# DLRM tower: VectorE turns the later tiles' chunks by 32x32 blocks, from one gathered table; four hot groups move into the last tile

## Chip, cores and metric

One core of a Trainium2 chip runs the kernel. The metric is the device time of one execution in microseconds (us); lower is better.

## What is computed

A recommender's tower for a batch of 2048 samples: 40 embedding tables are looked up, every pair of fields interacts through its own 32x32 matrix, and a three-layer MLP follows on the 780 interactions and 16 dense features.

```python
e = stack([tbl_f[ids[:, f]] for f in range(40)], axis=1)      # (2048, 40, 32), f32
I, J = triu_indices(40, k=1)                                  # 780 pairs
z = einsum('bke,kef,bkf->bk', e[:, I], W, e[:, J])            # (2048, 780)
h = concatenate([z, dense_ctx], axis=1)                       # (2048, 796)
h = maximum(h @ W_top1 + b_top1, 0)                           # 512
h = maximum(h @ W_top2 + b_top2, 0)                           # 256
y = h @ W_top3                                                # (2048, 1)
```

## The kernel before

**Layout.** The batch is cut into 4 tiles of 512 samples. The 40 fields are put in an order and cut into 10 chunks of 4. For a tile, a chunk's embeddings stand transposed in SBUF as 128 partitions (4 fields x 32 dimensions) by 512 samples, in f32; `et(n, c)` names them. Chunks 0 to 2 are hot: their tables have 1000 or 1250 rows. Chunks 3 to 9 are cold, with tables of 1250 to 125000 rows; their `et` has two buffers, `et_even` and `et_odd`, by the tile's parity.

**Hot chunks** are looked up on TensorE. For each of the 8 or 10 blocks of 128 rows, VectorE (or, where `on_act` says so, ScalarE) compares the ids with the row numbers (L552, L472 and L475) into a one-hot tile, and TensorE multiplies it with the table in three bf16 pieces (L603). All 12 hot look-ups (3 chunks x 4 tiles) are done in the first stage, from 7.8 to 198 us. The one-hot tiles have 6 slots, and both comparing engines work 5 ahead.

**Cold chunks** are gathered by GpSimd (L451): 16 indirect DMAs for a chunk, one for each of 4 fields and 4 blocks of 128 samples, with a sample on each partition, into one of 6 slots of `rows`. Then TensorE turns them ("turn", L660): four transposes of 128x128 into the PSUM bank `aux_ps`, and ScalarE copies the bank to `et` (L506). A slot is gathered into again once its turn is done.

**Groups.** A tile's pairs form 50 groups, 4 hot (hot fields alone) and 46 cold, of 4 units each (some of 3). For a group TensorE multiplies 4 left fields with their matrices (`transform`: L626 for whole units, L631 for mixed ones) into `t_ps`, which has 3 slots of 2 banks; VectorE multiplies with the right fields (`products`, two instructions, L566); two groups later TensorE sums over the 32 dimensions (`sum_products`, L647) into `z_ps`, and ScalarE takes a finished block of z out (L479).

**Order.** `work()` writes one list, `PLAN`, and every engine walks it in order. The list is a row of steps; each step is a group's transform, the sums of the group two before, and then whatever is hung on it. First come the 26 look-ups of tile 0, then 62 steps of the first stage (`first_tile`): all hot groups of the four tiles and the cold ones of tile 0, with the look-ups of tiles 1 to 3 and 8 turns beside them; the hot groups of tile 3 are its last four, steps 58 to 61, and the turn of (tile 1, chunk 3) hangs on step 58. Then 46 steps for each of tiles 1, 2 and 3 (`steps_of`), with turns at steps 0, 1, 9, 17, 25 and 33, and the next tile's first at 42. The other steps carry slices of the previous tile's MLP: 28 of hid1 (L668), 8 of hid2 (L675), each four column tiles into `aux_ps`, and 2 of "out" (L690). One step has nothing. At the end stands the MLP of tile 3 alone (L680, L684, L690). So, counted from 0, groups 0 to 61 are the first stage's, and tiles 1, 2 and 3 begin with groups 62, 108 and 154.

A turn waits on TensorE for the chunk's gathers; `products` on VectorE waits for `et` and for the transform; `transform` waits for `et` and for a free slot of `t_ps`, freed by VectorE's products.

Of the kernel before, what the change touches and what calls it, by code (L numbers as in the profile page):

```python
# [88 lines left out]
ONEHOT_SLOTS = 6  # L89
# [71 lines left out]


def steps_of(n):

    steps = [[] for _ in range(NC)]
    for k, c in TURN_AT.items():
        steps[k].append(("turn", n, c, 0))
    if n + 1 < TILES:
        steps[NEXT_TURN_AT].append(("turn", n + 1, HOT, 0))
    for m, first in enumerate(HID1_FROM):  # L170
        for t in range(Z_BLOCKS):
            steps[first + t].append(("hid1", n - 1, m, t))
    for m, first in enumerate(HID2_FROM):
        for t in range(HID1 // P):
            steps[first + t].append(("hid2", n - 1, m, t))
    for t in range(HID2 // P):
        steps[OUT_FROM + t].append(("out", n - 1, 0, t))
    return steps
# [45 lines left out]
def constants():  # L224
# [4 lines left out]
    return {"ident": np.eye(P, dtype=np.float32), "pick": pick}  # L229


def lay_out(inputs):
# [26 lines left out]
    out = {"ids": np.ascontiguousarray(ids.reshape(TILES * BT, P, FIELDS).transpose(1, 0, 2)), "hot_ids": np.ascontiguousarray(ids[:, list(HOT_FIELDS)].T.astype(np.int16)),  # L259
# [9 lines left out]
def dlrm_tower_kernel(nc, x, out):  # L269
# [3 lines left out]
    with ctx:  # L273
# [60 lines left out]
        dense_loaded = sem("dense_loaded")  # L334
# [120 lines left out]

        @block.scalar
        def _(act):
# [19 lines left out]
            def take_z(n, b, g):  # L477
                act.wait_ge(prod_used, g + 1)
                nc.scalar.activation(z_place(n, b), z_ps[:, :], ACT.Copy).then_inc(z_taken, 1)  # L479
                if b == 0:  # L480
# [3 lines left out]
                                  ).then_inc(dense_loaded, 16)  # L484

            ahead = ONEHOT_SLOTS - 1
            for kind, n, c, k in PLAN:
                if kind == "hot":
                    j = HOT_STEP[n, c, k] + ahead
# [257 lines left out]
```

## Time and profile before

| | us |
|---|---|
| median of 3 runs | 664.91 (662.94 to 666.89) |
| the profiled execution | 664.16 |
| its span, first to last instruction | 662.4 |

| engine | busy us | share of the span |
|---|---|---|
| TensorE (PE) | 635.5 | 96% |
| VectorE (DVE) | 519.0 | 78% |
| GpSimd (POOL) | 432.7 | 65% |
| ScalarE (ACT) | 152.3 | 23% |

TensorE's matmuls overlap, so its busy time is not time at its peak. GpSimd's busy time leaves out the 0.30 us between two of its DMAs. The page gives busy shares by slices of the span, TensorE's granted clock, the chain of work that ended last, and groups of instructions by line; the timelines give single instructions.

### The profile page before, as it was taken

How to read it: one execution, taken by the hardware profiler on the slowest of the kernel's cores; microseconds unless marked ns; L12 is line 12 of the kernel's file. 1: busy time of each engine (PE TensorE's matmuls, PEld its weight loads, DVE VectorE, ACT ScalarE, POOL GpSimd, SP SyncE). 2: the span in 40 equal slices, each digit the busy share in tenths (PEclk: the TensorE clock that was granted, in tenths of full speed). 3: DMA queues.
4: the chain of work that ended last, by engine and by line, in shares of the span. 5: the costliest groups of instructions: out<-in, count | busy, mean ns of one | idle time of the engine just before them, and what ended most of it. 6: DMA issues, size and time to landing. Idle time of an engine off the chain costs nothing.

```text
span 662.4 us, 14061 instructions
## 1 busy us (share of the span) xinstructions
PE 635.5 (96%) x6248; PEld 186.1 (28%) x6248; DVE 519.0 (78%) x490; ACT 152.3 (23%) x185; POOL 432.7 (65%) x452
## 2 busy tenths in 40 slices
PE   4899999999999999999999999999959999999998
PEld 1333333333332222222222222222212222222243
DVE  6998999999989877887887778878855878887700
ACT  1047676775821100110111001101100100110101
POOL 4777777777777777777777777777777777600000
PEclk9899999999999999999999999999988999999999
DMA  8932222100104100000000010011000000000000
GB/s 237 319 66 48 46 48 46 15 14 15 15 15 157 16 15 15 14 14 14 15 15 14 14 16 14 14 14 15 14 14 14 15 15 14 13 1 1 2 1 0
DMA packets 24349, 22.59 MB, mean 34 GB/s; under 512 B 8208, under 2 KB 22688, under 8 KB 24160
## 3 DMA queue, kind: packets, MB, share of 16 engines
q0 software_dynamic: 14336, 7.37, 7.5%
q1 hardware_dynamic: 9536, 13.83, 7.0%
q8 instruction: 49, 0.80, 0.5%
q10 hardware_dynamic: 416, 0.49, 0.3%
q14 instruction: 12, 0.10, 0.1%
HBM read 21.65 MB, written 0.01 MB: 33 GB/s over the span
## 4 chain that ended last, share of the span: by engine, by line
POOL 56%; PE 24%; issue 18%; DMA 1%; ACT 0%; ACTq 0%; POOLq 0%
POOL rows L451 56%; PE z_ps L647 7%; PE t_ps L626 6%; PE t_ps L680 4%; PE aux_ps L668 4%; PE t_ps L631 1%; PE t_ps L684 1%; PE aux_ps L675 1%; DMA ids_all<-in_ids 1%; PE aux_ps L660 1%; DMA rows<-in_tbl,ids_all 0%; PE aux_ps L690 0%; ACT h L530 0%; ACTq L460 0%; ACT y L534 0%
## 5 line engine op out<-in xcount | busy, mean ns | idle before, releaser
L451 POOL DMA_INDIRECT rows<-in_tbl,ids_all x448 | 432.5, 965 | 143.4 <-issue 136.2
L566 DVE TENSOR_TENSOR prod<-t_ps,et_odd 128x1024 f32<-128x1024 f32 x180 | 208.6, 1202 | 58.0 <-PE t_ps L626 42.6
L566 DVE TENSOR_TENSOR prod<-t_ps,et_even 128x1024 f32<-128x1024 f32 x180 | 208.3, 1200 | 37.0 <-PE t_ps L626 31.2
L647 PE MATMUL z_ps<-prod,pick_sb 128*32 128x512 f32 x1560 | 213.4, 606 | 0.0
L626 PE MATMUL t_ps<-et_hot,w 32*128 32x512 f32 x704 | 102.4, 640 | 0.7 <-ACT et_even L506 0.7
L647 PEld LDWEIGHTS z_ps<-prod,pick_sb 128*32 128x32 f32 x1560 | 31.7, 108 | 155.5 <-DVE prod L566 120.5
L511 ACT ACTIVATE h<-aux_ps,b 128x512 f32<-128x512 f32 x12 | 8.2, 688 | 240.4 <-PE aux_ps L668 240.4
L552 DVE TENSOR_SCALAR onehot<-ids,numbers_raw 128x2048 bf16<-128x2048 int16 (+1 forms) x82 | 56.0, 726 | 0.8 <-DMA ids<-in_hot_ids 0.8
L603 PE MATMUL aux_ps<-onehot,numbers_raw 128*32 128x512 bf16 x392 | 45.3, 394 | 11.3 <-DVE onehot L552 11.3
L472 ACT ACTIVATE onehot<-ids,numbers_raw 128x1024 bf16<-128x1024 int16 x44 | 50.2, 1140 | 25.4 <-PE aux_ps L603 24.5
L668 PE MATMUL aux_ps<-z_even,w 128*32 128x512 f32 x384 | 55.0, 592 | 0.0
L566 DVE TENSOR_TENSOR prod<-t_ps,et_hot 128x1024 f32<-128x1024 f32 (+1 forms) x40 | 42.7, 1111 | 7.1 <-PE t_ps L631 5.6
L475 ACT ACTIVATE onehot<-onehot 128x1024 bf16<-128x1024 bf16 x44 | 46.5, 1057 | 1.4
L626 PEld LDWEIGHTS t_ps<-et_hot,w 32*128 32x128 f32 x704 | 28.7, 182 | 60.4 <-DVE prod L566 33.7
L603 PE MATMUL aux_ps<-onehot,low 128*32 128x512 bf16 x392 | 45.1, 392 | 0.0
L603 PE MATMUL aux_ps<-onehot,rest 128*32 128x512 bf16 x392 | 44.9, 390 | 0.0
L626 PE MATMUL t_ps<-et_even,w 32*128 32x512 f32 x288 | 43.0, 640 | 0.0
L626 PE MATMUL t_ps<-et_odd,w 32*128 32x512 f32 x288 | 41.5, 640 | 0.0
L660 PE MATMUL aux_ps<-ident_sb,rows 128*128 128x128 f32 x112 | 18.7, 291 | 11.7 <-DMA rows<-in_tbl,ids_all 11.1
L668 PE MATMUL aux_ps<-z_odd,w 128*32 128x512 f32 x192 | 27.5, 592 | 0.0
L675 PE MATMUL aux_ps<-h,w 128*32 128x512 f32 x192 | 25.0, 592 | 0.0
L603 PEld LDWEIGHTS aux_ps<-onehot,numbers_raw 128*32 128x32 bf16 x392 | 13.1, 99 | 35.0 <-issue 21.2
(42 smaller groups left out, 284.4 us busy)
## 6 DMA issues: line engine op xcount, KB each, us to landing
rows<-in_tbl,ids_all POOLq DMA_INDIRECT x448, 2.4
ids<-in_hot_ids SPq DMA_DIRECT2D x12, 512.0 KB, 6.1
w<-in_w SPq DMA_DIRECT2D x1, 1792.0 KB
w<-in_pairs SPq DMA_DIRECT2D x2, 576.0 KB, 10.8
w<-in_pairs SPq DMA_DIRECT2D x2, 448.0 KB, 9.4
numbers_raw<-in_hot SPq DMA_DIRECT2D x1, 640.0 KB, 9.1
w<-in_pairs SPq DMA_DIRECT2D x2, 320.0 KB, 8.1
numbers_raw<-in_hot SPq DMA_DIRECT2D x1, 512.0 KB, 7.5
```

The source lines that it names most:

```text
L451: nc.gpsimd.indirect_dma_start(rows[:, q % ROW_SLOTS, b, s * DIM:(s + 1) * DIM], None, x[f"tbl_{field}"], bass.IndirectOffsetOnAxis(ap=ids ...
L472: nc.scalar.activation(to, ids16[:, u % IDS_SLOTS, fields, :], ACT.Abs, bias=minus_row_number[:, k:k + 1]).then_inc(distance_made, 1)
L475: nc.scalar.activation(to, to, ACT.Relu, bias=1.0, scale=-1.0).then_inc(onehot_made_act, 1)
L552: nc.vector.tensor_scalar(onehot[:, j % ONEHOT_SLOTS, first:PER, :], ids16[:, u % IDS_SLOTS, first:PER, :], row_number[:, k:k + 1], None, ...
L566: nc.vector.tensor_tensor(prod[:, g % PROD_SLOTS, 2 * half:2 * half + size, :], ps[:, 0:size, :], et(n, right).unsqueeze(1).to_broadcast([ ...
L603: last = nc.tensor.matmul(aux_ps[s * DIM:(s + 1) * DIM, :], piece[part][:, BLOCKS_BEFORE[c] + k, s, :], onehot[:, j % ONEHOT_SLOTS, s, :], ...
L626: last = nc.tensor.matmul(to, w[rows_a, W_AT[right, m], :], et(n, m)[rows_a, :], start=True, stop=True, tile_position=(a * DIM, 0))
L647: last = nc.tensor.matmul(z_ps[col * DIM:(col + 1) * DIM, :], pick[:, slot, :], prod[:, g % PROD_SLOTS, u, :], start=(g == column[0]), sto ...
L660: last = nc.tensor.transpose(aux_ps[:, b * P:(b + 1) * P], rows[:, q % ROW_SLOTS, b, :], ident[:, :])
L668: last = nc.tensor.matmul(aux_ps[q * DIM:(q + 1) * DIM, :], w1[:, t, at], z_place(n, t), start=(t == 0), stop=(t == Z_BLOCKS - 1), tile_po ...
L675: last = nc.tensor.matmul(aux_ps[q * DIM:(q + 1) * DIM, :], w2[:, t, at], h1[:, t, :], start=(t == 0), stop=(t == HID1 // P - 1), tile_pos ...
L680: return nc.tensor.matmul(last_bank(m), w1[:, t, m * P:(m + 1) * P], z_place(TILES - 1, t), start=(t == 0), stop=(t == Z_BLOCKS - 1))
```

## The change

- The 21 turns of tiles 1 to 3 leave TensorE and ScalarE. VectorE makes each with one `transpose` of 128x512 that turns each 32x32 block by itself, straight from `rows` to `et` ("block"). It waits for the gathers, and from tile 2 on for the products that read the buffer two tiles before. TensorE and VectorE wait for `turned` before they use such a chunk.
- For this to give the same layout, a gather of tiles 1 to 3 brings rows of four fields at once: partitions 32s to 32s+31 take the rows of 32 samples in field s of the chunk. All cold tables are joined to one for it, and the row is the id plus the number of rows before its table. VectorE adds these up (`find_rows`, 7 instructions of 128x48) after group 24's products. There are 16 gathers of 128 rows for a chunk, as before. Tile 0 keeps its gathers and its turns on TensorE.
- The hot groups of tile 3 go from the end of the first stage to the last tile, behind its first 8 cold groups: the first stage has 58 steps, the last tile 50.
- The turns stand at other steps: (1, 3) and (1, 4) at steps 52 and 56 of the first stage; chunks 5 to 9 at steps 6, 12, 17, 25 and 33 of tiles 1 and 2 and at 9, 15, 22, 29 and 37 of tile 3; the next tile's chunks 3 and 4 at steps 41 and 45. The MLP's slices move one step back, to 3 to 9, 11 to 17, 19 to 25, 27 to 33, 35 to 42, 44 and 45. Steps 0, 1, 2, 10, 18, 26, 34 and 43 carry none, nor do 46 to 49 of the last tile.
- One-hot tiles have 9 slots; ScalarE compares 8 ahead, VectorE 5 as before. ScalarE makes 27 of the 104 compares and not 22: three of tile 0, and six of tile 1 where it made four.
- Each tile's dense features have a semaphore of their own. The DMAs of the later tiles' ids (3 of 80 KB) become one of 172 KB and a small one.

```diff
-ONEHOT_SLOTS = 6
+ONEHOT_SLOTS = 9
+AHEAD_DVE, AHEAD_ACT = 5, ONEHOT_SLOTS - 1
...
-    return hot[0] + blocks[0] + hot[1] + blocks[1] + blocks[2] + blocks[3] + hot[2] + blocks[4] + blocks[5] + hot[3]
+    return hot[0] + blocks[0] + hot[1] + blocks[1] + blocks[2] + blocks[3] + hot[2] + blocks[4] + blocks[5]
+
+def later_tile(n):
+
+    return COLD_GROUPS if n < TILES - 1 else COLD_GROUPS[:Z_SLOTS] + HOT_GROUPS + COLD_GROUPS[Z_SLOTS:]
...
-FIRST_TURN_AT = {0: (0, 3), 7: (0, 4), 12: (0, 5), 19: (0, 6), 26: (0, 7), 33: (0, 8), 40: (0, 9), 58: (1, 3)}
+FIRST_TURN_AT = {0: (0, 3), 7: (0, 4), 12: (0, 5), 19: (0, 6), 26: (0, 7), 33: (0, 8), 40: (0, 9)}
+ROWS_FOUND_AT = 24
+FIRST_BLOCK_TURN_AT = {52: (1, 3), 56: (1, 4)}
...
-    return (n == 1 and c > 0 and k in (2, 6)) or (n >= 2 and k in (1, 4, 7))
-TURN_AT = {0: 4, 1: 5, 9: 6, 17: 7, 25: 8, 33: 9}
-NEXT_TURN_AT = 42
-HID1_FROM = (2, 10, 18, 26)
-HID2_FROM = (34, 38)
-OUT_FROM = 43
+    few = {(0, 1): (3,), (0, 2): (1, 5), (1, 0): (1, 5), (1, 1): (2, 6), (1, 2): (2, 6)}
+    return k in (few.get((n, c), ()) if n < 2 else (1, 4, 7))
+TURN_AT = {n: {5: 6, 6: 12, 7: 17, 8: 25, 9: 33} if n < TILES - 1 else {5: 9, 6: 15, 7: 22, 8: 29, 9: 37}
+           for n in range(1, TILES)}
+NEXT_TURN_AT = {3: 41, 4: 45}
+LAYERS = {("hid1", 0): (3, (1,) * 7), ("hid1", 1): (11, (1,) * 7), ("hid1", 2): (19, (1,) * 7),
+          ("hid1", 3): (27, (1,) * 7), ("hid2", 0): (35, (1,) * 4), ("hid2", 1): (39, (1,) * 4),
+          ("out", 0): (44, (1, 1))}
...
+            pool.wait_ge(rows_known, COLD)
+            for n in range(1, TILES):
                 for c in range(HOT, CHUNKS):
                     q = turns_to(n, c) - 1
+                    await_slot(q)
+                    for j in range(BLOCKS):
+                        at = (n - 1) * BLOCKS + j
+                        b, first = j // PER, j % PER * DIM
+                        nc.gpsimd.indirect_dma_start(
+                            rows[:, q % ROW_SLOTS, b, first:first + DIM], None, x["tables"],
+                            bass.IndirectOffsetOnAxis(ap=row_of[:, c - HOT, at:at + 1], axis=0),
+                        ).then_inc(gathered[q % ROW_SLOTS], 16)
...
+            def block_turn(n, c):
+                q = turns_to(n, c) - 1
+                dve.wait_ge(gathered[q % ROW_SLOTS], GATHERS * (q // ROW_SLOTS + 1))
+                if n >= 2:
+
+                    dve.wait_ge(prod_made, PAIRS_BEFORE[groups_to(n - 2)])
+                nc.vector.transpose(et(n, c), rows[:, q % ROW_SLOTS].rearrange("p b d -> p (b d)")).then_inc(turned, 1)
+
+            def find_rows():
+                dve.wait_ge(cold_ids_loaded, 32)
+                for c in range(COLD):
+                    nc.vector.tensor_scalar(row_of[:, c, :], cold_ids[:, c, :], base[:, c:c + 1], None,
+                                            ALU.add).then_inc(rows_known, 1)
```

## Rows read from the trace of the kernel before

**Rows 1.** The page's 40 slices: TensorE's busy tenths and granted clock.

```profile
PE   4899999999999999999999999999959999999998
...
PEclk9899999999999999999999999999988999999999
```

**Rows 2.** The page's chain that ended last, by engine.

```profile
POOL 56%; PE 24%; issue 18%; DMA 1%; ACT 0%; ACTq 0%; POOLq 0%
```

**Rows 3.** The gathers' tile `rows`: duration in ns (min/median/max), first and last start.

```profile
L451 POOL DMA_INDIRECT rows<-in_tbl,ids_all x448: 940/944/1492, 7.6 to 575.4; - x150
...
DMA to landing us min/median/max: 2.2/2.4/3.3
```

**Rows 4.** TensorE's timeline: start, us, engine, line, operation, count, [idle before <-releaser].

```profile
358.00 0.63 PE L660 MATMUL aux_ps<-ident_sb,rows 128*128 128x128 f32 x4 [1.55 <-DMA rows<-in_tbl,ids_all]
...
404.19 0.66 PE L660 MATMUL aux_ps<-ident_sb,rows 128*128 128x128 f32 x4
...
404.77 1.14 PE L626 MATMUL t_ps<-et_even,w 32*128 32x512 f32 x8
...
488.23 1.06 PE L647 MATMUL z_ps<-prod,pick_sb 128*32 128x512 f32 x6
498.10 1.09 PE L660 MATMUL aux_ps<-ident_sb,rows 128*128 128x128 f32 x4 [8.81 <-DMA rows<-in_tbl,ids_all]
```

**Rows 5.** VectorE's timeline, its products; neighbours without a gap are merged.

```profile
199.57 11.02 DVE L566 TENSOR_TENSOR prod<-t_ps,et_even 128x1024 f32<-128x1024 f32 x10 [0.36 <-PE t_ps L626]
...
211.06 2.36 DVE L566 TENSOR_TENSOR prod<-t_ps,et_hot 128x1024 f32<-128x1024 f32 x2 [0.47 <-PE t_ps L631]
...
220.83 2.35 DVE L566 TENSOR_TENSOR prod<-t_ps,et_odd 128x1024 f32<-128x1024 f32 x2
...
352.43 2.36 DVE L566 TENSOR_TENSOR prod<-t_ps,et_even 128x1024 f32<-128x1024 f32 x2 [0.22 <-PE t_ps L626]
355.58 2.36 DVE L566 TENSOR_TENSOR prod<-t_ps,et_even 128x1024 f32<-128x1024 f32 x2 [0.80 <-PE t_ps L626]
359.85 2.36 DVE L566 TENSOR_TENSOR prod<-t_ps,et_even 128x1024 f32<-128x1024 f32 x2 [1.90 <-PE t_ps L631]
...
403.39 2.36 DVE L566 TENSOR_TENSOR prod<-t_ps,et_even 128x1024 f32<-128x1024 f32 x2 [0.57 <-PE t_ps L626]
...
406.05 2.36 DVE L566 TENSOR_TENSOR prod<-t_ps,et_even 128x1024 f32<-128x1024 f32 x2 [0.30 <-PE t_ps L626]
...
408.97 2.36 DVE L566 TENSOR_TENSOR prod<-t_ps,et_even 128x1024 f32<-128x1024 f32 x2 [0.57 <-PE t_ps L626]
...
488.43 2.35 DVE L566 TENSOR_TENSOR prod<-t_ps,et_odd 128x1024 f32<-128x1024 f32 x2 [0.80 <-PE t_ps L626]
501.28 2.36 DVE L566 TENSOR_TENSOR prod<-t_ps,et_odd 128x1024 f32<-128x1024 f32 x2 [10.49 <-PE t_ps L631]
...
507.62 2.36 DVE L566 TENSOR_TENSOR prod<-t_ps,et_odd 128x1024 f32<-128x1024 f32 x2 [0.71 <-PE t_ps L626]
...
617.66 4.62 DVE L566 TENSOR_TENSOR prod<-t_ps,et_odd 128x1024 f32<-128x1024 f32 x4 [0.57 <-PE t_ps L626]
622.51 4.12 DVE L566 TENSOR_TENSOR prod<-t_ps,et_odd 128x1024 f32<-128x1024 f32 x4 [0.23 <-PE t_ps L631]
```

**Rows 6.** GpSimd's timeline: a gather beside compares, and tile 3's chunk 4's last.

```profile
41.41 1.34 POOL L451 DMA_INDIRECT rows<-in_tbl,ids_all  x1 [0.30 <-issue]
...
475.51 0.94 POOL L451 DMA_INDIRECT rows<-in_tbl,ids_all  x1 [0.30 <-issue]
```

**Rows 7.** Groups by shape: line, engine, shapes, count | busy us, mean ns | idle before.

```profile
L552 DVE TENSOR_SCALAR onehot<-ids,numbers_raw 128x2048 bf16<-128x2048 int16 x74 | 53.3, 762 | 0.8 <-DMA ids<-in_hot_ids 0.8
...
L552 DVE TENSOR_SCALAR onehot<-ids,numbers_raw 128x512 bf16<-128x512 int16 x8 | 3.0, 394 | 0.0
...
L540 DVE TENSOR_TENSOR rest<-numbers_raw 128x512 f32<-128x512 f32 x2 | 1.4, 683 | 4.7 <-DMA numbers_raw<-in_hot 4.7
```

**Rows 8.** GpSimd by windows: stretch, length, busy us (count), TensorE's clock, DMA share, GB/s.

```profile
50.00:75.00 25.00, 19.27 (x19) 1.00 0.31 58
```

More of the change, by code:

```diff
@@ L147, in beside_first_tile @@
         steps[k].append(("turn", n, c, 0))
+    for k, (n, c) in FIRST_BLOCK_TURN_AT.items():
+        steps[k].append(("block", n, c, 0))
     return steps
 def on_act(n, c, k):
-    return (n == 1 and c > 0 and k in (2, 6)) or (n >= 2 and k in (1, 4, 7))
-TURN_AT = {0: 4, 1: 5, 9: 6, 17: 7, 25: 8, 33: 9}
-NEXT_TURN_AT = 42
-HID1_FROM = (2, 10, 18, 26)
-HID2_FROM = (34, 38)
-OUT_FROM = 43
+    few = {(0, 1): (3,), (0, 2): (1, 5), (1, 0): (1, 5), (1, 1): (2, 6), (1, 2): (2, 6)}
[6 more added lines that the diff above has]
+          ("out", 0): (44, (1, 1))}
 def steps_of(n):
-    steps = [[] for _ in range(NC)]
-    for k, c in TURN_AT.items():
-        steps[k].append(("turn", n, c, 0))
+    steps = [[] for _ in later_tile(n)]
+    for c, k in TURN_AT[n].items():
+        steps[k].append(("block", n, c, 0))
     if n + 1 < TILES:
[L169 to L177, printed above, removed]
+        for c, k in NEXT_TURN_AT.items():
+            steps[k].append(("block", n + 1, c, 0))
+    for (kind, m), (first, counts) in LAYERS.items():
+        done = 0
+        for k, many in enumerate(counts):
+            steps[first + k] += [(kind, n - 1, m, done + x) for x in range(many)]
+            done += many
     return steps
@@ L193 @@
 JOB = {job: x for x, job in enumerate(JOBS)}
+BLOCK_TURN = {(n, c): x for x, (n, c) in enumerate((n, c) for kind, n, c, _ in PLAN if kind == "block")}
 FILLS = {job: x + 1 for x, job in enumerate(j for j in JOBS if j[0] != "hot")}
@@ L264, in lay_out @@
            "b2": np.ascontiguousarray(np.asarray(inputs["b_top2"]).reshape(-1, P).T)}
+    cold_ids = ids[:, list(FIELD[HOT * PER:])].reshape(TILES, BLOCKS, DIM, COLD, PER)[1:].transpose(4, 2, 3, 0, 1)
+    out["cold_ids"] = np.ascontiguousarray(cold_ids).reshape(P, COLD, -1)
+    out["tables"] = np.concatenate([np.asarray(inputs[f"tbl_{f}"]) for f in FIELD[HOT * PER:]])
     out |= {f"tbl_{f}": np.ascontiguousarray(inputs[f"tbl_{f}"]) for f in FIELD[HOT * PER:]}
@@ L326, in dlrm_tower_kernel @@
         aux_ps = pb("aux_ps", [P, TB])
-        ids_loaded = [sem(f"ids_loaded{n}") for n in range(TILES)]
+        ids_loaded = sem("ids_loaded")
+        cold_ids_loaded = sem("cold_ids_loaded")
+        rows_known = sem("rows_known")
+        turned = sem("turned")
         first_loaded = [sem(f"first_loaded{x}") for x in range(2)]
@@ L333, in dlrm_tower_kernel @@
         ident_loaded = sem("ident_loaded")
[L334 removed]
+        dense_loaded = [sem(f"dense_loaded{n}") for n in range(TILES)]
         w_loaded = {c: sem(f"w_loaded{c}") for c in range(1, CHUNKS)}
@@ L359, in et, with await_chunk @@
             return (et_odd if n % 2 else et_even)[c - HOT][:, :]
+        def await_chunk(engine, n, c):
+            if n > 0 and c >= HOT:
+                engine.wait_ge(turned, BLOCK_TURN[n, c] + 1)
+            else:
+                engine.wait_ge(aux_taken, made_by(n, c))
         def made_by(n, c):
@@ L495, in _ @@
                         take_z(*Z_LAST[n], n)
-                elif kind == "t" or not ends_job(kind, n, c, k):
+                elif kind in ("t", "block") or not ends_job(kind, n, c, k):
                     continue
```

84 lines of the change are left out of this document (49 added, 35 removed).

## The prediction

> **What bounds the kernel now.** I read the page first. TensorE has work in every slice but one, and its clock is whole except in two slices near the end [rows 1]; yet the chain that ended last runs for 56% of the span over GpSimd's gather line and for another 18% over the gaps between its instructions, and for 24% over TensorE [rows 2]. The reader is to see two things that take turns. Most of the time TensorE (with VectorE close behind) sets the pace; but the gathers form an unbroken chain of their own from 7.6 to 575.4 us [rows 3], and where a chunk's turn comes up before the chunk has landed, everything stands. TensorE's timeline shows where: it waits 8.81 us for the gathers of chunk 5 of tile 3. Its last sums before that start at 488.23, the turn at 498.10, and the turn's matmuls take 1.09 us where a turn at full clock takes 0.63 to 0.66 [rows 4], so the clock had fallen to its lower level and costs something after the wait too. A smaller wait, 1.55 us, is that for chunk 5 of tile 2, turned at 358.00 [rows 4].
>
> VectorE's products are the best clock of the loop, one pair of instructions per group. Their starts give three prices of a step [rows 5]: **2.92** with a slice of hid1 or hid2 in it (406.05 to 408.97), **2.66** with a turn (403.39 to 406.05), **2.30** with nothing (199.57 opens a run of ten products, five groups, and the next starts at 211.06: 11.49/5). In the first two TensorE is the limit: the products last 2.36 us and VectorE idles 0.57 and 0.30. In the third VectorE is, at some 2.36 of work less a small overlap. A step with a slice of "out" I take at 2.5: 617.66 to 622.51 is one empty step and one such, 4.85 - 2.30 [rows 5]. Check: 36 x 2.92 + 7 x 2.66 + 2.30 + 2 x 2.5 = 131.0 for a tile; tile 1 took 352.43 - 220.83 = 131.6 [rows 5].
>
> **The gathers, which the change does not shorten.** Before and after, a chunk is 16 gathers of 128 rows, and none of them waits for its slot: chunk follows chunk at 16 x 1.249 = 20.0 us (0.94 busy and 0.30 between) [rows 3, 6]. In the new order every slot is free over 80 us before GpSimd asks for it; the row numbers are made at group 24 of the 58 that end by 211 us, and GpSimd needs them only after tile 0's gathers, at 575.4 - 21 x 20.0 = 155. So I keep its times: the last issue of tile 3's chunk 9 at 575.4, landing 2.4 later [rows 3]; going back by 20.0 a chunk, the landings are 477.9 for (tile 3, chunk 4) (the row at 475.51 [rows 6] + 2.4), 497.9 for (3,5), 577.8 for (3,9), 398.0 for (2,7), 378.0 for (2,6), 358.0 for (2,5), which is where the old kernel's turn of that chunk stood waiting [rows 4], 338.1 for (2,4).
>
> **Part 1, turns from TensorE to VectorE.** TensorE loses 21 turns of 4 transposes and ScalarE 21 copies; ScalarE is mostly idle and gives nothing. An isolated turn step becomes an empty one: 2.66 - 2.30 = 0.36, x21 = 7.6 us less. It is not the whole 0.58 that a turn occupies TensorE (404.19 to 404.77 [rows 4]), because VectorE is the limit of an empty step. VectorE gets 21 block transposes of 128x512 in 4 bytes, which no row shows. Bounds: 0.39 (its compare of 128x512 [rows 7]) and 1.2 (a product of 128x1024, half of a pair [rows 5]); nearest is its 128x512 subtraction of SBUF operands, same size and type, 0.68 [rows 7], and I take 0.7. Of the 21, 17 stand in steps with a hid slice, where VectorE idles 0.57: 0.13 over, made up in the next step, as three product buffers let TensorE go on; price 0. What is queued behind a transposition on VectorE is the next group's products, and TensorE waits for these. Four lie open, (1,3) and (1,4) in the VectorE-bound steps 52 and 56, and (2,4) and (3,4) in the last step of a tile: +0.7 each.
>
> First what the trace shows: 128x512 costs VectorE 0.68 us in one pass over two 4-byte inputs [rows 7]. The Trainium skill, VectorE: DVE Perf Modes, "The three transpose paths", gives 311 ns for 128x128 in bf16; an estimate from that page, four such, would be 1.24 us, the upper bound above, and by it the sum would be that of rival A.
>
> **Part 2, four hot groups of tile 3 go from steps 58 to 61 to the last tile.** They take 220.83 - 211.06 = 9.8 us with one turn [rows 5]. Their work is not saved. It now stands behind the gathers that stall the end, so tiles 1 to 3 begin 10 us earlier and meet the gathers earlier.
>
> **Part 3, five compares from VectorE to ScalarE, more one-hot slots.** At most 5 x 0.76 = 3.8 us of VectorE's time [rows 7], at least nothing, as TensorE is busy beside it; I take 1.5. It counts only up to the first wait for a gather. The seven small additions at group 24 take at most 7 x 0.39 = 2.7 us, cost at least nothing, and vanish in the same wait.
>
> **The schedule.** Tile 1 begins at 211.06 - 1.5 + 1.4 = 211.0. A tile now has 36 hid steps, 8 empty and 2 out: 105.1 + 18.4 + 5.0 + 0.7 = 129.2, so tile 2 begins at 340.2. All of tile 1's turns find their chunks landed (the closest, chunk 7 at step 17, by about 2 us). In tile 2, chunk 5 at step 6 comes at 358.2, just right. Chunk 6 at step 12: 340.2 + 32.5 (steps 0 to 11) + 2.36 (its products) = 375.1, landing 378.0: VectorE waits 2.9. Chunk 7 at step 17: 340.2 + 2.5 (of that wait, as TensorE does 0.4 of work in it) + 47.1 + 2.36 = 392.2 against 398.0: waits 5.8. Behind it 10 us of earlier gains and losses are forgotten. Step 18 begins at 398.7; step 45's transposition is reached 78.3 later, 477.0, and (3,4) lands at 477.9: waits 0.9. Tile 3 begins at 477.9 + 0.7 = 478.6. Its other turns (steps 9, 15, 22, 29, 37) come 5 to 7.5 us after the landings: step 37 at 478.6 + 103.7 + 2.36 = 584.7 against 577.8. Its steps 0 to 47 are 36 hid, 10 empty, 2 out: 133.1, so its step 48 begins at 611.7. In the old trace the same step (the last run of four products) begins at 622.51 and 39.9 us follow [rows 5]. Span: 611.7 + 39.9 = **651.6**.
>
> The other way, by differences: 662.4 - 7.6 (turns) + 2.8 (open transposes) - 1.5 (compares) - 12.0 (old waits: 501.28 - 488.43 - 2.92 = 9.9, two slow steps after it 507.62 - 501.28 - 5.84 = 0.5, tile 2's 359.85 - 355.58 - 2.66 = 1.6 [rows 5]) + 9.0 (new waits, 9.6 less what TensorE does in them) = 653.1. I take 652.2. The profiled execution took 664.16 for its span of 662.4, so 654.0; it lies 0.75 below the median of the runs, so the two agree closely enough that I add nothing.
>
> **Rivals.** *A, the transposition is long* (1.22): 3.58 in a hid step, 0.66 over. Behind the last wait lie six of them: +0.5 for (3,4) and at most 5 x 0.66 = 3.3: up to 658. For it: no row shows the operation. Against: 0.68 for the same size.
>
> *B, GpSimd is held up by VectorE's transposes.* Between 50 and 75 us, with compares on VectorE, a gather takes 19.27/19 = 1.01 us [rows 8] and single ones 1.34, against 0.94 beside products [rows 6]; so some VectorE work does hold it. 16 transposes stand before (3,4)'s last gather; at 0.1 to 0.4 each that is 2 to 6 us later for tile 3: 656 to 660. The Trainium skill, GPSIMD Engine Reference, "Key points", says that GpSimd contends with VectorE instructions in a 2-port mode or with two SBUF inputs; by that the products (one input in PSUM) are free, and the trace agrees (0.94 beside them), and the transposition holds GpSimd only if it takes such a mode.
>
> *C, slower: the new gathers cost more each.* Offsets now come from a computed column and the rows from one table of all cold fields. 256 new gathers stand before (3,4)'s landing, so 0.056 us more each (6%) puts the end 14.3 us later, at the upper edge of no change (668.3); beyond that it is slower. Against: the old ones take 940 ns at least and 944 in the median [rows 3], over tables of 1250 to 125000 rows.
>
> *D, the new waits cost the clock.* 8.8 us of idling halved it before; 1.55 us did not [rows 4]. The new ones leave TensorE idle about 2 and 4 us. A fall costs 1 to 2 us, and 0.9 of it is absorbed at (3,4): 655 to 656. *E, better:* an isolated empty step runs at TensorE's own 2.66 - 0.58 = 2.08, ten of them behind the last wait: 2.2 us less, 652.
>
> *F, the gain is not there:* the turns go, but only the place of the wait moves. That needs tile 3 to start at 486 or later, that is, a gather pace 3% slower; it is C at half strength, 661.6 to 668.
>
> **Chances.** Forecast with D and E (650.5 to 656.5): 0.68; A and B (656 to 661): 0.19; F: 0.07; C: 0.06. The likeliest is 654.0. A measurement of this kernel tells 0.5% (3.3 us) from no change, so faster means under 661.6 and slower over 668.3: 0.87, 0.07, 0.06. For 8 in 10 the range takes in A and most of B: 650.5 to 660.
>
> **What would show it.** The gathers' first row unchanged in pace (0.94, last issue near 575); transposes of 0.6 to 0.75 us; steps of 2.30 where turns stood; waits of VectorE for gathers near 375 to 378, 392 to 398 and 477, none in tile 3 after its start; full clock after 480; 39.9 us behind the last run of four products. It is wrong if the last gather moves, if transposes pass 0.9 us, or if the empty steps stay at 2.66.

## The result, and the profile after

The changed kernel takes 658.42 us in the median of 4 runs (656.58 to 658.96) against 664.65 of the kernel before (4 runs): ratio 0.990, 95% interval 0.9882 to 0.9917. Run again beside other kernels it took 657.38 (0.9876, 0.9856 to 0.9895). It is faster by about 1%, as forecast in sign and inside the range of 650.5 to 660, but 4.4 us slower than the 654.0 that was named. The profiled execution took 658.21 us for a span of 656.4.

The page of the changed kernel, the lines that answer to [rows 1] and [rows 2]:

```profile
PE   4679999999999999999999999999999999999998
...
PEclk9789999999999999999999999999999999999999
...
PE 93%; ACT 3%; DVE 2%; issue 2%; DMA 1%; ACTq 0%; DVEq 0%
```

The hole and the two slices of lower clock near the end are gone, and GpSimd has left the chain: 56% and 18% of "issue" before, now 93% TensorE. Something new is in it, 3% ScalarE, and slices 2 and 3, in the first stage, have lost what the later ones won: their busy digits are 6 and 7 and were 8 and 9, their clock digits 7 and 8 and were 8 and 9.

The tile `rows` of the changed kernel (median in the middle; first and last start), beside [rows 3]:

```profile
L507 POOL DMA_INDIRECT rows<-in_tables,row_of x336: 940/944/1327, 155.4 to 575.2; - x168
L494 POOL DMA_INDIRECT rows<-in_tbl,ids_all x112: 940/947/1764, 7.8 to 154.1; - x112
...
L628 DVE STREAM_TRANSPOSE et_odd<-rows x14: 699/701/704, 210.2 to 589.6; 128x512 f32<-128x512 f32 x14
L628 DVE STREAM_TRANSPOSE et_even<-rows x7: 700/702/702, 341.7 to 448.3; 128x512 f32<-128x512 f32 x7
```

The new gathers cost what the old ones did, and the last starts at 575.2 instead of 575.4. A block transposition takes 0.70 us.

VectorE's timeline of the changed kernel at the first group, the starts of tiles 1, 2 and 3, and near the end, beside [rows 5]:

```profile
38.90 2.35 DVE L618 TENSOR_TENSOR prod<-t_ps,et_hot 128x1024 f32<-128x1024 f32 x2 [3.15 <-PE t_ps L700]
45.02 1.82 DVE L618 TENSOR_TENSOR prod<-t_ps,et_hot 128x1024 f32<-128x1024 f32 x2 [3.76 <-PE t_ps L700]
...
222.26 2.34 DVE L618 TENSOR_TENSOR prod<-t_ps,et_odd 128x1024 f32<-128x1024 f32 x2
...
352.42 5.81 DVE L618 TENSOR_TENSOR prod<-t_ps,et_even 128x1024 f32<-128x1024 f32 x5
...
482.38 4.60 DVE L618 TENSOR_TENSOR prod<-t_ps,et_odd 128x1024 f32<-128x1024 f32 x4
...
578.91 4.62 DVE L618 TENSOR_TENSOR prod<-t_ps,et_odd 128x1024 f32<-128x1024 f32 x4 [0.56 <-PE t_ps L695]
584.37 2.36 DVE L618 TENSOR_TENSOR prod<-t_ps,et_odd 128x1024 f32<-128x1024 f32 x2 [0.85 <-PE t_ps L695]
587.30 2.36 DVE L618 TENSOR_TENSOR prod<-t_ps,et_odd 128x1024 f32<-128x1024 f32 x2 [0.57 <-PE t_ps L695]
...
609.67 11.02 DVE L618 TENSOR_TENSOR prod<-t_ps,et_odd 128x1024 f32<-128x1024 f32 x10 [0.21 <-PE t_ps L695]
```

The last row is the tile's last five groups, steps 45 to 49; step 48 begins at 616.56.

Where the 6.0 us of span (662.4 to 656.4) went, from such starts: up to tile 1's first products 1.4 more (222.26 against 220.83, though 9.8 us of hot groups had left: the first stage's 58 remaining steps end 11.2 later than before); tile 1 1.4 less (130.2 against 131.6); tile 2 2.9 less, 1.6 of it the old wait; tile 3 up to its last two groups 3.0 less (134.2 for 48 steps against 137.2 for 44 with the long wait); behind them 0.1 less. The transposes, which were to bring most, brought little, and the first stage took back what the moved groups had freed.

TensorE's timeline of the changed kernel shows where the first stage lost it (neighbours are merged):

```profile
15.14 0.40 PE L672 MATMUL aux_ps<-onehot,low 128*32 128x512 bf16 x4
18.64 0.45 PE L672 MATMUL aux_ps<-onehot,numbers_raw 128*32 128x512 bf16 x4 [3.11 <-ACT et_hot L555]
...
25.29 0.40 PE L672 MATMUL aux_ps<-onehot,low 128*32 128x512 bf16 x4
29.27 0.62 PE L672 MATMUL aux_ps<-onehot,numbers_raw 128*32 128x512 bf16 x4 [3.57 <-issue]
...
37.44 1.14 PE L700 MATMUL t_ps<-et_hot,w 32*32 32x512 f32 x32
42.29 0.66 PE L729 MATMUL aux_ps<-ident_sb,rows 128*128 128x128 f32 x4 [3.72 <-issue]
```

and ScalarE's timeline of the same kernel shows what stood before each:

```profile
24.33 1.13 ACT L528 ACTIVATE onehot<-ids,numbers_raw 128x1024 bf16<-128x1024 int16 x1
25.50 1.06 ACT L531 ACTIVATE onehot<-onehot 128x1024 bf16<-128x1024 bf16 x1
26.46 1.14 ACT L528 ACTIVATE onehot<-ids,numbers_raw 128x1024 bf16<-128x1024 int16 x1
27.62 1.06 ACT L531 ACTIVATE onehot<-onehot 128x1024 bf16<-128x1024 bf16 x1
28.59 0.58 ACT L555 ACTIVATE et_hot<-aux_ps 128x512 f32<-128x512 f32 x1
```

TensorE finishes chunk 1's look-up near 25.7 us and cannot begin chunk 2's until ScalarE has copied `aux_ps`. ScalarE works its list in order, and the compares for steps up to 8 ahead stand before the copy; each is two halves of some 2.2 us, and ScalarE reaches the copy at 28.59. The same happens three times, 3.1, 3.6 and 3.7 us.

### The profile page after: what moved, and what is told of

It reads as the page before. It is cut to its first block, busy times and chain, and to the rows that moved or that the text cites. A ratio compares the mean times of both kernels' runs of the same rounds, so it can differ in the third digit from the quotient of the medians.

```text
span 656.4 us, 13899 instructions
## 1 busy us (share of the span) xinstructions
PE 633.1 (96%) x6164; PEld 182.8 (28%) x6164; DVE 527.2 (80%) x513; ACT 161.0 (25%) x184; POOL 432.3 (66%) x452
## 4 chain that ended last, share of the span: by engine, by line
PE 93%; ACT 3%; DVE 2%; issue 2%; DMA 1%; ACTq 0%; DVEq 0%
PE z_ps L716 29%; PE t_ps L695 27%; PE aux_ps L737 11%; PE aux_ps L672 10%; PE t_ps L700 7%; PE t_ps L749 4%; PE aux_ps L744 3%; PE t_ps L753 1%; ACT onehot L528 1%; DVE prod L618 1%; DMA numbers_raw<-in_hot 1%; ACT onehot L531 1%; PE aux_ps L729 1%; PE aux_ps L759 0%; DVE onehot L604 0%
## 5 line engine op out<-in xcount | busy, mean ns | idle before, releaser
L507 POOL DMA_INDIRECT rows<-in_tables,row_of x336 | 318.6, 948 | 102.4 <-issue 102.1
L494 POOL DMA_INDIRECT rows<-in_tbl,ids_all x112 | 113.4, 1013 | 41.2 <-issue 33.8
L528 ACT ACTIVATE onehot<-ids,numbers_raw 128x1024 bf16<-128x1024 int16 x54 | 61.5, 1139 | 26.6 <-PE aux_ps L672 25.1
L531 ACT ACTIVATE onehot<-onehot 128x1024 bf16<-128x1024 bf16 x54 | 57.1, 1057 | 1.7
L604 DVE TENSOR_SCALAR onehot<-ids,numbers_raw 128x2048 bf16<-128x2048 int16 (+1 forms) x77 | 53.1, 727 | 4.0 <-PE aux_ps L672 4.0
L535 ACT ACTIVATE z_odd<-z_ps 128x512 f32<-128x512 f32 x12 | 7.2, 597 | 165.1 <-PE z_ps L716 165.1
L695 PE MATMUL t_ps<-et_even,w 32*128 32x512 f32 x288 | 45.4, 640 | 0.2 <-DVE prod L618 0.2
L695 PE MATMUL t_ps<-et_odd,w 32*128 32x512 f32 x288 | 44.4, 640 | 0.0
L535 ACT ACTIVATE z_even<-z_ps 128x512 f32<-128x512 f32 x12 | 7.2, 597 | 123.4 <-PE z_ps L716 123.4
```

Of the source, the lines that this page charges most:

```text
L494: nc.gpsimd.indirect_dma_start(rows[:, q % ROW_SLOTS, b, s * DIM:(s + 1) * DIM], None, x[f"tbl_{field}"], bass.IndirectOffsetOnAxis(ap=ids ...
L507: nc.gpsimd.indirect_dma_start(rows[:, q % ROW_SLOTS, b, first:first + DIM], None, x["tables"], bass.IndirectOffsetOnAxis(ap=row_of[:, c - ...
L528: nc.scalar.activation(to, ids16[:, u % IDS_SLOTS, fields, :], ACT.Abs, bias=minus_row_number[:, k:k + 1]).then_inc(distance_made, 1)
L531: nc.scalar.activation(to, to, ACT.Relu, bias=1.0, scale=-1.0).then_inc(onehot_made_act, 1)
L604: nc.vector.tensor_scalar(onehot[:, j % ONEHOT_SLOTS, first:PER, :], ids16[:, u % IDS_SLOTS, first:PER, :], row_number[:, k:k + 1], None, ...
L695: last = nc.tensor.matmul(to, w[rows_a, W_AT[right, m], :], et(n, m)[rows_a, :], start=True, stop=True, tile_position=(a * DIM, 0))
```

## Experiments

Theory: (1) the longer first stage is ScalarE's compares before its copies; (2) the gathers' chain is fixed, so what the first stage loses or gains shows only as far as no wait for a gather takes it up; (3) the moved hot groups give nothing by themselves; (4) a lone empty step costs more than one in a row. Rivals: the transposes or row additions lengthen the first stage; the moved groups are the gain; VectorE pays for each transposition.

### e1: ScalarE's compares as before

```diff
-    few = {(0, 1): (3,), (0, 2): (1, 5), (1, 0): (1, 5), (1, 1): (2, 6), (1, 2): (2, 6)}
-    return k in (few.get((n, c), ()) if n < 2 else (1, 4, 7))
+    return (n == 1 and c > 0 and k in (2, 6)) or (n >= 2 and k in (1, 4, 7))
```

> The changed kernel with ScalarE's compares chosen as before (22, none of tile 0 and none of tile 1's chunk 0), all else as changed. Theory: the changed kernel's first stage is 11 us longer because ScalarE works its list in order, so that its copy of a looked-up chunk out of aux_ps stands behind two or four 2.2 us compare halves, and TensorE waits 3.1, 3.6 and 3.7 us for the bank. It expects the first products near 33.7 us (38.90 in the changed kernel), the second group's near 36 (45.02), tile 1's first products at 213 (222.26), then waits for gathers that the changed kernel does not have: about 4.6 us at step 17 of tile 2 (chunk 7 lands near 398) and under 1 us at (3,4), tile 3's start at 478.5, and 654 us in all: of the 9 us only 4 come out. Rival: the first stage is longer through the transposes, the row additions or the new order of loads, and the compares are innocent: tile 1 starts at 220 to 222, no wait for gathers, 658.

657.5 us (654.71 to 657.89), ratio 0.9876 (0.9857 to 0.9896), where 654 was expected; the profiled execution is the shortest, 654.71 with a span of 652.9. VectorE's timeline:

```profile
34.22 2.34 DVE L617 TENSOR_TENSOR prod<-t_ps,et_hot 128x1024 f32<-128x1024 f32 x2
36.87 1.82 DVE L617 TENSOR_TENSOR prod<-t_ps,et_hot 128x1024 f32<-128x1024 f32 x2 [0.31 <-PE t_ps L699]
...
213.22 2.34 DVE L617 TENSOR_TENSOR prod<-t_ps,et_odd 128x1024 f32<-128x1024 f32 x2
...
390.98 2.35 DVE L617 TENSOR_TENSOR prod<-t_ps,et_even 128x1024 f32<-128x1024 f32 x2 [0.57 <-PE t_ps L694]
397.50 0.71 DVE L627 STREAM_TRANSPOSE et_even<-rows 128x512 f32<-128x512 f32 x1 [4.16 <-DMA rows<-in_tables,row_of]
398.13 4.58 DVE L617 TENSOR_TENSOR prod<-t_ps,et_even 128x1024 f32<-128x1024 f32 x4
405.20 2.36 DVE L617 TENSOR_TENSOR prod<-t_ps,et_even 128x1024 f32<-128x1024 f32 x2 [2.49 <-PE t_ps L694]
```

Tile 1 starts at 213.22, 9.0 us earlier, so the five compares made the longer stage (e1 keeps the nine slots and ScalarE's 8 ahead, which alone do no harm); of the 11.2 us some 2 are left for transposes, row additions and the rest. TensorE does wait at the same three places here too, but for shorter, and for others:

```profile
17.59 0.40 PE L671 MATMUL aux_ps<-onehot,numbers_raw 128*32 128x512 bf16 x4 [2.27 <-DVE onehot L603]
...
25.82 0.40 PE L671 MATMUL aux_ps<-onehot,numbers_raw 128*32 128x512 bf16 x4 [1.18 <-DVE onehot L603]
...
34.83 0.63 PE L728 MATMUL aux_ps<-ident_sb,rows 128*128 128x128 f32 x4 [1.25 <-DMA rows<-in_tbl,ids_all]
```

So of the 9.0 us, (3.11 + 3.57 + 3.72) - (2.27 + 1.18 + 1.25) = 5.7 are longer waits. The changed kernel also has three stretches of some 3 us at the lower clock there and e1 one (the last section has them); two more at half speed are an estimated 3 us, which is the rest. The forecast wait for chunk 7 of tile 2 is there, 4.16 us, and behind it the lower clock (the step from 400.37 to 405.20 is 4.83 us, where a lone empty step's follower takes 3.19). Tile 3 starts at 478.90, 3.5 us earlier. In the profile 3.5 of 9.0 us come out; in the medians (657.5 against 658.42 and 657.38) nothing that can be measured. So the cause of the longer stage is shown; that mending it alone makes the kernel faster is not. Why its other runs were 3 us longer than the profiled one no trace shows.

### e2: the compares and slots alone, on the kernel before

```diff
-ONEHOT_SLOTS = 6
+ONEHOT_SLOTS = 9
+AHEAD_DVE, AHEAD_ACT = 5, ONEHOT_SLOTS - 1
...
-    return (n == 1 and c > 0 and k in (2, 6)) or (n >= 2 and k in (1, 4, 7))
+    few = {(0, 1): (3,), (0, 2): (1, 5), (1, 0): (1, 5), (1, 1): (2, 6), (1, 2): (2, 6)}
+    return k in (few.get((n, c), ()) if n < 2 else (1, 4, 7))
```

> The kernel before with only the new choice of ScalarE's compares (27), 9 one-hot slots and ScalarE 8 ahead. Theory: the first stage grows by the same 9 to 10 us (first products near 39, tile 1's first products near 230 instead of 220.83), and the waits for gathers that stood at chunk 5 of tile 2 (1.6 us) and of tile 3 (8.8 us and a slow clock behind it) take it up: the time stays at 661 to 665. Rival (the loss of the first stage adds to the time as it is): 672 to 674. Rival (compares innocent): 664.7 with tile 1 still at 221.

663.72 us, ratio 0.9975 (0.9962 to 0.9989); the profiled execution, 660.98, is the shortest of ten. The first products come at 38.96, tile 1's at 229.48, 8.7 us later than before, and the kernel is not slower. TensorE's timeline at chunk 5 of tile 3, beside [rows 4]:

```profile
494.83 1.06 PE L647 MATMUL z_ps<-prod,pick_sb 128*32 128x512 f32 x6
496.58 0.63 PE L660 MATMUL aux_ps<-ident_sb,rows 128*128 128x128 f32 x4 [0.69 <-DMA rows<-in_tbl,ids_all]
```

8.7 us lost at the beginning are paid out of the waiting: of the 8.81 us 0.69 is left, and the 1.55 us at chunk 5 of tile 2 are gone; and since the clock does not fall behind so short a wait (0.63, not 1.09), a little is gained.

### e4: the hot groups alone, on the kernel before

```diff
-    return hot[0] + blocks[0] + hot[1] + blocks[1] + blocks[2] + blocks[3] + hot[2] + blocks[4] + blocks[5] + hot[3]
+    return hot[0] + blocks[0] + hot[1] + blocks[1] + blocks[2] + blocks[3] + hot[2] + blocks[4] + blocks[5]
+
+def later_tile(n):
+    return COLD_GROUPS if n < TILES - 1 else HOT_GROUPS + COLD_GROUPS
...
-        steps[k].append(("turn", n, c, 0))
+        steps[k + late].append(("turn", n, c, 0))
```

The last tile begins with its hot groups here, and the turn of (1, 3) stands at step 57.

> The kernel before with only the four hot groups of tile 3 moved, to the head of the last tile; turns on TensorE, each as far from its chunk's groups as before, (1,3) at step 57. Theory: work moved behind the gathers fills the wait at the end but opens one earlier. Tile 1 starts near 211, chunk 5 of tile 2 is reached near 347 and lands at 358, so TensorE waits some 10 us there; tile 3 starts at 485 as before, its hot groups cover the old wait, and 8.8 us less wait there is 9.2 us more work behind it: 661 to 664, no change. Rival: filling the wait at the end is what gives the changed kernel its gain: 655 to 658.

665.42 us, ratio 1.000 (0.9988 to 1.0011). TensorE's timeline at chunk 5 of tile 2:

```profile
350.38 1.06 PE L652 MATMUL z_ps<-prod,pick_sb 128*32 128x512 f32 x6
358.49 1.09 PE L665 MATMUL aux_ps<-ident_sb,rows 128*128 128x128 f32 x4 [7.05 <-DMA rows<-in_tbl,ids_all]
```

The wait has only moved from tile 3 to tile 2, with its lower clock. The time is 1.4 us above the expected range, as tile 1 too waited 2.42 us, for its chunk 5, had the lower clock behind it (granted 0.61 from 220.5 to 224), and took 134.8 us.

### e6: e1 with the hot groups back in the first stage

```diff
-    return hot[0] + blocks[0] + hot[1] + blocks[1] + blocks[2] + blocks[3] + hot[2] + blocks[4] + blocks[5]
+    return hot[0] + blocks[0] + hot[1] + blocks[1] + blocks[2] + blocks[3] + hot[2] + blocks[4] + blocks[5] + hot[3]
...
-TURN_AT = {n: {5: 6, 6: 12, 7: 17, 8: 25, 9: 33} if n < TILES - 1 else {5: 9, 6: 15, 7: 22, 8: 29, 9: 37}
+TURN_AT = {n: {5: 6, 6: 12, 7: 17, 8: 25, 9: 33}
```

> The first of these four (compares as before, transposes on VectorE) with the four hot groups of tile 3 back at the end of the first stage and the last tile with 46 steps and the turns of tiles 1 and 2. Theory: tile 1 starts near 222, tile 3 near 482.5, no wait for gathers before that; then about 5 us for chunk 7 of tile 3 at step 17 (reached 532.5, lands 537.8): 654, the same as with the groups moved, within 1.5 us. Rival: the move is worth the 9 us of the old wait: 661 or more here.

658.08 us, ratio 0.9887 (0.9867 to 0.9908), not to be told from e1, where 654 was expected; the spans are 655.8 and 652.9. VectorE waits 6.3 us for two gathers, the longest 5.9 for chunk 7 of tile 3, where 5 were expected. So the turns' move to VectorE and their later places together carry the change's gain, and the moved groups none that the medians show. The two are not told apart. Tile 1, which waits for no gather in either kernel, takes 129.65 us in e6 against 131.6 before, so the steps themselves give some 2 us a tile; the shorter waits might have been had with the turns left on TensorE at later steps, and no run tests that.

### e5: e1 with every second gather of tiles 1 to 3 left out

```diff
-                    for j in range(BLOCKS):
+                    for j in range(0, BLOCKS, 2):
```

and the waits count 8 gathers for such a chunk. So half of the later tiles' cold rows are never fetched: this kernel leaves out a part of the work and serves for its time alone.

> e1 (ScalarE's compares as before) with every second gather of tiles 1 to 3 left out, 8 of 16 for a chunk, so half of those tiles' cold embeddings are stale. Theory: e1 is held by gathers in tile 2 alone (VectorE waits 4.16 us for chunk 7 and the clock falls behind it). With the gathers ahead nothing is left of that: tile 1 at 213.2, tiles 1 and 2 at 130.1 each, tile 3 at 473.5, span 647.5, 649.5 us (ratio to before about 0.976). Rival (gathers cost time in themselves, or the steps do): as e1, 655 to 657.

648.73 us, ratio 0.9755 (0.9736 to 0.9775), the clock whole in the profile. Tile 1 starts at 212.50, tile 3 at 472.25, and VectorE waits for none of these gathers. Tile 1 takes 130.15 us, as in e1 (130.16), so twice the gathers cost the steps beside them nothing. The 648.73 us are what the steps cost without the gathers' chain: e1 leaves 8.8 us (657.5 - 648.7) to it in the medians, 6.6 in the spans.

### e7: the empty steps together

```diff
-LAYERS = {("hid1", 0): (3, (1,) * 7), ("hid1", 1): (11, (1,) * 7), ("hid1", 2): (19, (1,) * 7),
-          ("hid1", 3): (27, (1,) * 7), ("hid2", 0): (35, (1,) * 4), ("hid2", 1): (39, (1,) * 4),
+LAYERS = {("hid1", 0): (3, (1,) * 7), ("hid1", 1): (10, (1,) * 7), ("hid1", 2): (17, (1,) * 7),
+          ("hid1", 3): (24, (1,) * 7), ("hid2", 0): (31, (1,) * 4), ("hid2", 1): (35, (1,) * 4),
...
-NEXT_TURN_AT = {3: 41, 4: 45}
+NEXT_TURN_AT = {3: 37, 4: 45}
```

> The changed kernel with hid1 and hid2 on steps 3 to 38 without the empty steps 10, 18, 26 and 34, the empty ones together at 39 to 43, and (n+1, 3) turned at 37. Theory: an empty step alone between two hid steps costs 2.27 + 3.19 with its follower, 5.46, and in a row 2.30, so four lone ones cost 4 x (5.46 - 2.92 - 2.30) = 1.0 us a tile: span 653.4, 655.3 us. Rival (only the number of empty steps counts): 658.4 as the changed kernel.

655.32 us (654.89 to 655.58), ratio 0.9848 (0.9832 to 0.9864), 2.1 us below the unaltered changed kernel beside it; the span is 653.5, as expected, and tiles 1 and 2 take 129.3 and 129.1 us (starts 222.15, 351.40 and 480.45). The rows for it stand above: from 578.91 two groups run without a gap (a hid step's products and the lone empty step's), the next starts at 584.37, the one after at 587.30. 584.37 - 578.91 = 5.46 for the empty step and its follower, where a turn and its follower took 2.66 + 2.92 = 5.58 [rows 5]. So a lone turn taken off TensorE gave 0.12 us.

### e9: the changed kernel unaltered, beside e5, e7 and e8

> The changed kernel unaltered, for the comparison with the three others on one chip: 658.4 us, ratio 0.99.

657.38 us (656.59 to 658.54), ratio 0.9876 (0.9856 to 0.9895), span 656.7.

### e8 and e10: everything mended

e8 is e1 with e7's order and later turns:

```diff
-TURN_AT = {n: {5: 6, 6: 12, 7: 17, 8: 25, 9: 33} if n < TILES - 1 else {5: 9, 6: 15, 7: 22, 8: 29, 9: 37}
-           for n in range(1, TILES)}
-NEXT_TURN_AT = {3: 41, 4: 45}
+TURN_AT = {n: ({4: 2} if n > 1 else {}) | ({5: 6, 6: 12, 7: 18, 8: 26, 9: 34} if n < TILES - 1
+                                            else {5: 9, 6: 15, 7: 22, 8: 30, 9: 38})
+           for n in range(1, TILES)}
+NEXT_TURN_AT = {3: 37}
```

> ScalarE's compares as before, the empty steps together, and the turns that met late chunks moved: chunk 7 at step 18 of tiles 1 and 2, chunk 4 of tiles 2 and 3 at step 2 of their own tile, chunks 8 and 9 one step later. Theory: tile 1 at 213.2, tile 2 at 342.4, one wait of some 2.5 us for chunk 7 of tile 2 (landing 398), tile 3 at 473.6, then 133.1 to its step 48 and 39.8 behind: span 646.5, 648.3 us, ratio to before 0.974. Rival (gathers bind as in e1, whatever the steps): 653 to 657.

655.99 us (653.78 to 656.17), ratio 0.9854 (0.9836 to 0.9872): 7.7 us more than expected. VectorE's timeline names the larger cause; beside it there is a wait of 1.69 us for chunk 7 of tile 2:

```profile
449.75 2.36 DVE L618 TENSOR_TENSOR prod<-t_ps,et_even 128x1024 f32<-128x1024 f32 x2 [0.57 <-PE t_ps L695]
457.10 0.71 DVE L628 STREAM_TRANSPOSE et_odd<-rows 128x512 f32<-128x512 f32 x1 [5.00 <-DMA rows<-in_tables,row_of]
457.74 4.59 DVE L618 TENSOR_TENSOR prod<-t_ps,et_even 128x1024 f32<-128x1024 f32 x4
464.82 3.49 DVE L618 TENSOR_TENSOR prod<-t_ps,et_even 128x1024 f32<-128x1024 f32 x3 [2.50 <-PE t_ps L695]
```

The turn of (3, 3), put four steps earlier to stay in a hid step, stood at 452 for a chunk that lands at 457, and that nobody needs for another eight steps. e10 puts it at step 42:

```diff
-NEXT_TURN_AT = {3: 37}
+NEXT_TURN_AT = {3: 42}
```

> e8 with the turn of the next tile's chunk 3 at step 42 and not 37. In e8 it stood before its chunk had landed: 5.0 us of wait and 2.4 us of slow clock behind it in tile 2. Theory: that goes, 0.7 us comes for the transposition in a VectorE-bound step: tile 3 at 472.5, span 645.7, 647.5 us, ratio 0.973. Rival (another gather binds next): 650 or more, with the wait shown at its turn.

**649.3 us** (648.97 to 649.86), ratio 0.9753 (0.974 to 0.9767), span 647.2: 2.5% below the kernel before, 1.2 to 1.4% below the changed one (657.38 and 658.42), and 1.8 us above the 647.5 expected. Tile 1 starts at 213.54, tile 3 at 473.88; one wait for a gather is left, 1.94 us for chunk 7 of tile 2.

### e3: only tile 0's compares back

```diff
-    few = {(0, 1): (3,), (0, 2): (1, 5), (1, 0): (1, 5), (1, 1): (2, 6), (1, 2): (2, 6)}
+    few = {(1, 0): (1, 5), (1, 1): (2, 6), (1, 2): (2, 6)}
```

> The changed kernel with only the three compares of tile 0 back on VectorE; the two of tile 1's chunk 0 stay on ScalarE. Theory (a ScalarE copy waits for just the compares listed ahead of it): the first two waits for aux_ps, 3.1 and 3.6 us, go; the third, before the turn of (0,3), stays, as the copy of chunk 2 still stands behind four halves of 2.2 us: first products near 34.3, the second group's 4 us later than in e1, near 40.5, tile 1 at 217. Rival (the number of compares on ScalarE or the 8 ahead matter, not their place): half of it or none, first products at 36 to 39 with the second group's 6 us behind.

One execution alone, 653.25 us. The first two waits for `aux_ps` are gone (first products at 33.09), the third is not; TensorE's timeline:

```profile
31.83 1.14 PE L700 MATMUL t_ps<-et_hot,w 32*32 32x512 f32 x32
36.66 0.63 PE L729 MATMUL aux_ps<-ident_sb,rows 128*128 128x128 f32 x4 [3.69 <-ACT et_hot L555]
```

Tile 1 starts at 216.91, as expected. The second group came 1.9 us later than in e1 (38.75 against 36.87), not 4, since e1 waits there 1.25 us for a gather and its own first products come 1.13 us later (34.22). Each wait belongs to the compares that stand before that copy. And though tile 1 starts 3.7 us later than in e1, tile 3 starts 1.5 us earlier (477.35 against 478.90): tile 2 comes late enough to wait for none of its own chunks, where e1 waits 4.16 us and has the lower clock behind it, and only 0.36 us are waited for chunk 4 of tile 3.

### e11: each block transposition made twice

```diff
-                nc.vector.transpose(et(n, c), rows[:, q % ROW_SLOTS].rearrange("p b d -> p (b d)")).then_inc(turned, 1)
+                nc.vector.transpose(et(n, c), rows[:, q % ROW_SLOTS].rearrange("p b d -> p (b d)")).then_inc(turned_once, 1)
+                dve.wait_ge(turned_once, BLOCK_TURN[n, c] + 1)
+                nc.vector.transpose(et(n, c), rows[:, q % ROW_SLOTS].rearrange("p b d -> p (b d)")).then_inc(turned, 1)
```

> The changed kernel with each of the 21 block transposes made twice, the second after the first. Prices one transposition by its double. Theory: the four in VectorE-bound steps cost 0.75 each, the 17 in hid steps find 0.57 of idle time in each of two steps and cost nothing to 0.3 each: 3 to 8 us more, 661.5 to 666. Rival (VectorE's time counts in full): 15.5 us more, 674.

667.49 us (664.96 to 669.36), 9 to 10 us more than the changed kernel, where 3 to 8 or 15.5 were expected: between the two. VectorE's timeline at one in a hid step followed by hid steps:

```profile
240.44 2.36 DVE L619 TENSOR_TENSOR prod<-t_ps,et_odd 128x1024 f32<-128x1024 f32 x2 [0.56 <-PE t_ps L698]
242.71 0.70 DVE L629 STREAM_TRANSPOSE et_odd<-rows 128x512 f32<-128x512 f32 x1
243.45 0.71 DVE L631 STREAM_TRANSPOSE et_odd<-rows 128x512 f32<-128x512 f32 x1
244.09 4.58 DVE L619 TENSOR_TENSOR prod<-t_ps,et_odd 128x1024 f32<-128x1024 f32 x4
249.51 1.23 DVE L619 TENSOR_TENSOR prod<-t_ps,et_odd 128x1024 f32<-128x1024 f32 x1 [0.84 <-PE t_ps L698]
```

249.51 - 240.44 = 9.07 for three steps that take 3 x 2.92 = 8.77: the second one costs 0.3 there, and 0.75 in an empty step (step 52, 3.65 against 2.90 us). By these prices the 21 make 8.1 us (17 x 0.3 + 4 x 0.75); 1 to 2 stay unexplained. The first costs nothing: in the changed kernel the steps with a transposition and a slice of hid are as long as those without, as at 587.30 to 590.22.

## Why the prediction was right or wrong

**The bound and the gathers' chain: right.** No gather became dearer or later (944 ns, last start 575.2), so rivals C and F are out. 25 gathers ran beside a transposition in the changed kernel and none took over 0.95 us: rival B is out. The Trainium skill (GPSIMD Engine Reference, "Key points") says that GpSimd contends with VectorE instructions in a 2-port mode or with two SBUF inputs; by these 25 gathers the transposition behaves like neither.

**Part 1, the transposition: right in its cost** (0.70 forecast, 0.70 measured; nothing in hid steps, about 0.6 open, as step 57 starts 2.90 instead of 2.30 after step 56). Rival A is out, and with it the estimate of 1.24 us from the Trainium skill's 311 ns for 128x128 in bf16 (VectorE: DVE Perf Modes, "The three transpose paths"): it took the time to grow by four, and the measured 0.70 us decides. **Wrong in what TensorE gains by it.** "2.66 - 2.30 = 0.36, x21" took the price of an empty step from a row of them. Alone between two hid steps it makes its follower 3.19 long, so that the pair is 5.46 and a turn's removal gives 0.12; e7 shows this, as putting them together gives 2.1 us in the median and 3.2 in the span. With four such steps in a tile that is 1 us of each: 130.2 and 130.0 against the 129.2 forecast, and 134.2 against 133.1 for the last 48 steps. Rival E had the lone step cheaper than the row's, 2.08 against 2.30; with its follower it is 0.24 dearer (5.46 - 2.92 = 2.54).

**Part 2, the moved groups: right** that their work is not saved; e4 and e6 show that they are worth nothing alone, and nothing that the medians show on top of the rest.

**Part 3, the compares: wrong, and the step that failed.** It asked only what VectorE saves (at most 3.8 us, at least nothing, 1.5 taken), and of ScalarE it had written under part 1 that it is "mostly idle and gives nothing". The lower bound was false: the compares cost 9.0 us (e1). A busy share of 23% says nothing of a queue in order; what stands behind two or four halves of 2.2 us is the copy that frees the one bank TensorE fills next.

**The schedule: right in its way, wrong in its first number.** "Tile 1 begins at 211.0" was 222.26. With 11 us lost there, none of the forecast waits (2.9, 5.8, 0.9) came up, and they paid for two thirds of the loss: tile 3 started 3.8 us late (482.38 against 478.6), not 11. In e1, where the loss is taken away, the waits are 4.16 at chunk 7 and nothing at chunk 6, step 18 of tile 2 begins at 398.13 (398.7 forecast) and tile 3 at 478.90 (478.6). The rest is sums: 3.8 + 1.1 - 0.1 = 4.8 over the forward sum of 651.6. So the size was missed by the compares and the lone steps. The range held in part by its own reasoning, that the gathers' chain takes up what happens before it, and in part by luck: a loss that it had put at nothing took the place of the waits that it had forecast.

**Rival D** was half seen: in e1 a wait of 4.2 us was followed by a step 1.6 us too long, in the changed kernel there is no such wait.

## What to carry to other kernels

When work moves to an engine that looks idle, write down what it must do next for somebody else and how long the new pieces are: two or four pieces of 2.2 us before a 0.6 us copy of a shared bank cost 9.0 us, and all five compares had taken 3.8 on the engine relieved. Where two chains of their own pace (here TensorE's steps and GpSimd's gathers) meet, a loss or gain before the meeting point shows only as far as the wait there allows, so price both alone (e5 does it) and place each consumer as late as its own users allow. A price taken from a run of equal steps doesn't hold for one alone between longer ones.

## What was not expected of the hardware

A wait of TensorE's of 7 to 9 us was followed by matmuls at the lower of the clock's two levels (granted 0.50, that is 1.2 of 2.4 GHz; 1.09 us where 0.63 to 0.66 is usual, in the kernel before and in e4); waits of 1.55 us (before) and 0.69 us (e2) were not (0.63). Already e1's idle time, 3.55 us by TensorE's rows, was: eight sums that take 1.06 us elsewhere took 1.94 right behind it.

```profile
394.70 1.13 PE L694 MATMUL t_ps<-et_even,w 32*128 32x512 f32 x4
399.37 1.18 PE L694 MATMUL t_ps<-et_even,w 32*128 32x512 f32 x4 [3.55 <-DVE prod L617]
400.49 1.94 PE L715 MATMUL z_ps<-prod,pick_sb 128*32 128x512 f32 x8
```

All three waits for `aux_ps` in the changed kernel were followed by it: the granted clock is 0.52 from 18.7 to 22.2, 0.50 from 29.3 to 32.2 and 0.57 from 42.3 to 45.5, and the look-up's matmuls take 0.66 to 0.68 us there, and then 0.40. The kernel before and e1 have one such stretch (0.51 from 17.45 to 20.7, and from 18.0 to 21.5), behind a wait of 2.27 us. The length of the last wait alone does not decide it: in e2 waits of 2.44 us (before 18.41) and 3.06 us (before 41.90) left the clock at 1.00. What does, no run here shows.
